# Six of eight superchunks by mask products in the MLP pass of a four-layer graph network

**Trace summary.** How to read it: one execution, slowest core, us unless ns; L and a number is a source line. 1 busy time by engine, 2 the same in 40 slices (tenths; PEclk the granted TensorE clock), 3 DMA queues, 4 the chain that set the end, 5 groups by cost and what they waited for, 6 DMA issues and landing times. The chain is left out here.

```text
span 8381.2 us, 176484 instructions
## 1 busy us (share of the span) xinstructions
PE 6868.8 (82%) x51048; PEld 4996.3 (60%) x51048; DVE 5536.9 (66%) x10388; ACT 1881.6 (22%) x4847; POOL 5697.9 (68%) x5699
## 2 busy tenths in 40 slices
PE   4788867778778738988888789999998699999995
PEld 3677745555555526666666456666666366666663
DVE  9999976666666665555555466666666476666664
ACT  0577723333333310000000211111111211111110
POOL 2212267777777767777777677777777677777777
PEclk9999979999999969999999899999999899999998
DMA  4400026555555524444444434444444344444443
GB/s 184 175 16 16 14 82 152 153 151 152 151 152 150 153 63 136 136 133 130 129 132 130 133 108 125 119 123 120 119 120 118 117 127 122 119 120 121 120 121 85
DMA packets 798777, 1011.06 MB, mean 121 GB/s; under 512 B 354371, under 2 KB 392131, under 8 KB 795812
## 3 DMA queue, kind: packets, MB, share of 16 engines
q1 hardware_dynamic: 502038, 606.66, 23.9%
q0 software_dynamic: 182464, 194.54, 12.8%
q10 hardware_dynamic: 114198, 208.88, 6.6%
HBM read 624.18 MB, written 385.31 MB: 120 GB/s over the span
## 5 line engine op out<-in xcount | busy, mean ns | idle before, releaser
L911 POOL DMA_INDIRECT gat<-node_table,idx x2640 | 2605.9, 987 | 840.7 <-issue 749.1
L911 POOL DMA_INDIRECT gat<-typed_table,idx x2640 | 2572.5, 974 | 868.9 <-issue 747.8
L1955 PE MATMUL ps<-big 128*128 128x320 bf16 x14700 | 2268.9, 306 | 158.6 <-DVE big L1421 106.7
L1955 PE MATMUL ps<-shared,big 128*128 128x320 bf16 x14700 | 2082.3, 300 | 254.1 <-DVE big L1441 199.7
L1955 PEld LDWEIGHTS ps<-shared,big 128*128 128x128 bf16 x14700 | 1426.7, 98 | 931.2 <-DVE big L1441 286.8
L1955 PEld LDWEIGHTS ps<-big 128*128 128x128 bf16 x14700 | 1455.3, 100 | 750.6 <-DVE big L1421 135.5
L1009 ACT COPY dmp<-ps 128x256 f32<-128x256 f32 x1568 | 580.4, 370 | 2576.6 <-PE ps L1973 2555.9
L2019 PE MATMUL ps<-ident,gat 128*128 128x128 f32 x3136 | 619.3, 280 | 483.4 <-DMA gat<-node_table,idx 241.6
L1434 DVE SCALAR_TENSOR_TENSOR picked_nodes<-node_ids,nodes_in_groups,ps 128x320 f32<-128x320 f32 x980 | 529.3, 540 | 672.7 <-PE ps L1955 433.2
L1558 DVE TENSOR_TENSOR_SCAN scn<-flags,scn,ps 128x256 f32<-128x256 bf16 x1176 | 872.7, 742 | 149.0 <-PE ps L2019 147.1
L2019 PEld LDWEIGHTS ps<-ident,gat 128*128 128x128 f32 x3136 | 391.8, 142 | 718.8 <-issue 697.7
(11 more groups left out here) (314 smaller groups left out, 7455.1 us busy)
## 6 DMA issues: line engine op xcount, KB each, us to landing
big<-node_masks SPq DMA_DIRECT2D x686, 320.0 KB
scan_rows<-dmp ACTq DMA_DIRECT2D x784, 256.0 KB
flags<-keep_and_type_rows SPq DMA_DIRECT2D x784, 128.0 KB
node_masks<-big SPq DMA_DIRECT2D x245, 320.0 KB, 2.2
spread_table<-tsl SPq DMA_DIRECT2D x101, 576.0 KB
shared<-spread_table SPq DMA_DIRECT2D x196, 288.0 KB
gat<-node_table,idx POOLq DMA_INDIRECT x2640
gat<-typed_table,idx POOLq DMA_INDIRECT x2640
```

The costliest lines, as they stand in the source:

```text
L911: nc.gpsimd.indirect_dma_start(gat[:, k, g // ST, g % ST, :], None, table[:, :], bass.IndirectOffsetOnAxis(ap=idx[:, k, g:g + 1], axis=0)) ...
L1955: last = nc.tensor.matmul(product_bank(q, n), by[:, tile_of(q, n), a, :], rows[:, t, a, :, :].rearrange("p d b -> p (d b)"), start=a == 0 ...
```

**Starting point.**

| | before |
|---|---|
| median of 3 runs | 8385.47 us |
| the profiled execution, own time | 8382.97 us |
| its span | 8381.2 us |
| PE busy (share of the span) | 6868.8 us (82%) |
| DVE busy | 5536.9 us (66%) |
| ACT busy | 1881.6 us (22%) |
| POOL busy | 5697.9 us (68%) |
| L911 gathers, all passes | 5280, 0.95 us and up each |
| L1955 product matmuls, all passes | 29400 |
| masks stored / loaded, 320 KB each | 245 / 686 |

**Task.**

```python
h = jnp.maximum(_layernorm(x, axis=-1), 0.0)
# L1: one small MLP per edge, then a maximum per destination
xi, xj = x[dst], x[src]
h = jnp.concatenate([xi, xj - xi], axis=-1)
h = jax.nn.relu(h @ W1 + b1)
h = jax.nn.relu(h @ W2 + b2)
out = jax.ops.segment_max(h, dst, num_segments=x.shape[0])
# L2, L3 (twice): msg = h[src] * weight, segment_sum over dst, then dense products
```

**Patch.** In the MLP pass six of eight superchunks get their last group by a product, not four, so two gathers in eight superchunks are left out there. The masks rotate through three tiles instead of two, the products through PSUM banks 7 and 3 instead of bank 7 alone, and the turned scans, which used banks 2 and 3, use bank 2 alone. All six masks are made and stored in the MLP pass; the weighted sum, which made two of its six masks, now loads all six. The third tile lies over rows that are scattered before the pass, so its first mask waits for the scatter.

```diff
-BY_PRODUCT = {1: (0, 2, 4, 6), 2: (0, 1, 2, 4, 5, 6), ...
-TILES = {1: (0, 1, 0, 1), 2: (0, 1, 2, 0, 1, 2), ...
-BANKS = {1: ((7, 0), (7, 0), (7, 0), (7, 0)), ...
+BY_PRODUCT = {1: (0, 1, 2, 4, 5, 6), 2: (0, 1, 2, 4, 5, 6), ...
+TILES = {1: (0, 1, 2, 0, 1, 2), 2: (0, 1, 2, 0, 1, 2), ...
+BANKS = {1: ((7, 0), (3, 0), (7, 0), (3, 0), (7, 0), (3, 0)), ...
-SINGLE_BACK = False
+SINGLE_BACK = True
...
                 since(dve, s_pgt, last_user(q, c, n, TILES))
+                if q == MLP and b == 2 and is_at(s, n):
+                    dve.wait_ge(s_scat, 16 * J)
```

More of the change, by code:

```diff
@@ L80 @@
 TILE_LOADS = 8 + 4
-BY_PRODUCT = {1: (0, 2, 4, 6), 2: (0, 1, 2, 4, 5, 6), 3: (0, 2, 4, 5, 6), 4: (0, 2, 4, 5, 6)}
-TILES = {1: (0, 1, 0, 1), 2: (0, 1, 2, 0, 1, 2), 3: (0, 1, 2, 0, 1), 4: (0, 1, 2, 0, 1)}
-BANKS = {1: ((7, 0), (7, 0), (7, 0), (7, 0)), 2: ((6, 0), (7, 0), (6, 0), (7, 0), (6, 0), (7, 0)),
+BY_PRODUCT = {1: (0, 1, 2, 4, 5, 6), 2: (0, 1, 2, 4, 5, 6), 3: (0, 2, 4, 5, 6), 4: (0, 2, 4, 5, 6)}
+TILES = {1: (0, 1, 2, 0, 1, 2), 2: (0, 1, 2, 0, 1, 2), 3: (0, 1, 2, 0, 1), 4: (0, 1, 2, 0, 1)}
+BANKS = {1: ((7, 0), (3, 0), (7, 0), (3, 0), (7, 0), (3, 0)), 2: ((6, 0), (7, 0), (6, 0), (7, 0), (6, 0), (7, 0)),
          3: ((6, 0), (7, 0), (6, 0), (7, 0), (6, 0)), 4: ((6, 0), (7, 0), (6, 0), (7, 0), (6, 0))}
```

**Forecast.** The TensorE and VectorE chain was to bind the MLP pass: 18.4 us a half round, 0.4 to 0.6 us more a round, 20 to 30 us over 49 rounds, plus some 5 us; 8415 us, range 8375 to 8445.

**Effect.** The edit hardly moved the run time (+0.34%).

The kernel after takes 8413.48 us (median of 8 runs, 8406.0 to 8416.77), the kernel before, run beside it, 8383.4 us (8 runs). The ratio is 1.0034, 95% interval 1.0023 to 1.0045: slower by 30 us, and clear of the spread.

A forecast was written before the change was run, and what follows sets the result against it.

The forecast's parts named there:

- two gathers fewer a round: MLP pass: 26 gathers, not 28, let GpSimd do a round in 33.8 us; 127 us less, not expected to show.
- the distance from one product to the next across the step without a product: MLP pass: 8.04 us between product starts while TensorE waits for VectorE's next mask, counted in each half round.
- The further product steps: MLP pass: two more a half round, each 4.74 us of product and 0.44 us of turning, together 10.36 us.
- the tile that is turned once a round: MLP pass: brings the round's growth from 0.4 to 0.6 us.
- a second product ahead of the first step: Ahead of the MLP pass's first step: one more product there adds some 5 us.
- The weighted sum: Later pass: loses 98 masks on VectorE (80 us busy), gains as many loads, keeps its gathers; counted as nothing.
- One bank for turned scans: MLP pass: shouldn't bind, as ScalarE empties the bank within a step.
- The other side: MLP pass: mask wait overlapped, GpSimd stays the pace, 127 us gained, 8260 us; chance of any faster result 0.14.

**Why the prediction was right in its cause and short in its size.**

**The cause was right, and is shown.** The prediction said that two gathers fewer a round would not pay, because the chain between TensorE and VectorE would then be longer than GpSimd's work in a round of eight superchunks. In a step without a product, TensorE can't start the next product until VectorE has picked the last one, filled, added and made the mask. The gap from one product's start across that step to the next is 8.04 us before and, in the two halves of a round, 8.09 and 8.17 us after. Before, GpSimd's 28 gathers took longer (a round of 36.41 us), so the gap cost nothing; after, TensorE's products and that gap are the round, 37.18 us. Making the mask at the start of VectorE's step, with nothing else changed, brought the kernel after from 8413.5 to 8302.0 us; the same move in the kernel before brought nothing (8382.7 beside 8379.7 us). This pair of runs names the main cause: VectorE's order of work puts the mask behind the pick, and the change moved that order onto the path that sets the end.

**The count of products.** The prediction put halves of a round together, 8.04 us across the gap and 5.18 us for each further product. With five products of eight, the same sum gives 34.5 us for TensorE, under GpSimd's time, so that kernel should be faster than both: it took 8332.0 us with a round of 35.49 us. A cost for each product would have given about 8398 us. Four, five and six products therefore don't lie on a line.

**Terms of the sum.** The forecast of 8415 us is a sum, and the term in it that was mis-sized is the distance from one product to the next across the step without a product. The prediction took 8.04 us, from one such pair in the kernel before, for both halves of a round. After the change it is 8.09 us in one half and 8.17 us in the other, where TensorE waits another 0.38 us before it turns the new superchunk. The further product steps were sized right: 5.18 us forecast, 5.17 measured. So a round, 37.0 us by the prediction with the tile that is turned once a round, took 37.18 us. It grew by 0.76 us where 0.4 to 0.6 were forecast, and the pass grew by 38.7 us where 20 to 30 were forecast. The 5 us forecast for a second product ahead of the first step were 1.1 us: the two products took TensorE 10.87 us instead of 5.58 for one, but before the change it had waited 2.79 us for the first gathers there, and after it the pass's first product started 1.6 us earlier.

**The weighted sum was counted as nothing and became 9 us shorter.** That term was put at nothing because the pass keeps its gathers. It keeps them, but each became a little shorter: 966 ns on average between 3300 and 4500 us before and 958 ns after. With 26 gathers a round and 49 rounds that is 10 us. In the kernel after with the two masks made in the weighted sum again, a gather took 964 ns, and from first to last turning back the pass took 1579.4 us, between the 1572.9 us of the kernel after and the 1584.1 us of the kernel before. So loading these masks instead of making them accounts for 6.5 of these 11.2 us; no run shows where the rest comes from. (The 9 us are counted from the end of the MLP pass, and the stretch ahead of the weighted sum became 2 us longer.) Another 2.8 us came behind the weighted sum; they weren't forecast and are unexplained. That the total, 8413 us, lies so near the forecast of 8415 us is luck: too little for the MLP pass and nothing for a gain in the weighted sum cancelled.

**One bank for turned scans** was forecast not to bind. It is still in the kernel that makes the mask first and took 8302.0 us, and TensorE shows no idle time ahead of the turning back between 1500 and 2700 us of the kernel after.

**DMA traffic.** The stores of the two added masks raise it from 148 to 166 GB/s in the pass. With these two masks not stored but made again in the weighted sum, the round of the MLP pass stayed at 37.18 us at 148 GB/s, and the kernel took 8417.6 us, no faster.

**The other side was priced too low.** It was said that, with the mask wait hidden, the kernel could reach 8260 us (26 gathers at 1.30 us, a round of 33.8). With it hidden the round was 34.73 us and the kernel 8302 us. Two things stand above 33.8 us. The gathers had become slower, 1.027 us on average, not 0.997: 26 x (1.027 + 0.305) is 34.6 us. And TensorE was busy for 34.1 us of each round there, so it could not have kept to 33.8 us either.

The Trainium skill, Perfetto Trace Analysis, section "Identifying the Most-Contended Engine", advises taking the engine with the highest occupancy as the one to optimize, but judging TensorE by its weight loads and its share of peak work, not by its busy matmuls. The trace of the kernel before agrees. All engines (PE, PEld, DVE, ACT, POOL) between 2000 and 2200 us:

```profile
2000.00:2200.00 200.00, 159.06 (x1044) 118.67 (x1044) 128.78 (x258) 67.36 (x180) 153.34 (x154) 0.93 0.57 148
```

TensorE's matmuls are busy for 159 us and GpSimd for 153, which would name TensorE; its weight loads, 119 us, leave GpSimd first. The gaps say the same: GpSimd's are 0.3 us of issue each and never over 0.32 us, TensorE's are mostly waits for gathers. The kernel with five products confirms it, since one gather less and one product more made the round shorter.

**What to carry to other kernels.**

Moving work from a binding engine pays only down to the next chain, and that chain must be summed with its waits, not by busy time: here TensorE's instructions alone would have fitted into the old round (34.1 us busy against 36.41), with its waits for masks they did not (37.18). So before shifting work, look for idle time that today costs nothing, ask whether the order of instructions on the engine behind it causes it, and mend that first. When two limits cross, an intermediate amount can beat both ends, so try it.

**What the runs showed of the hardware.**

**A gather on GpSimd gets longer beside some instructions of VectorE.** A gather takes 0.95 us, but some take 1.0 to 1.6 us. In the timeline of the kernel after, such gathers overlap the mask instruction:

```profile
2009.14 0.82 DVE L1423 TENSOR_TENSOR big<-group_rows,group_ids 128x1280 bf16<-128x1280 f16 x1
2009.38 1.40 POOL L911 DMA_INDIRECT gat<-node_table,idx  x1 [0.30 <-issue]
...
2012.34 0.95 POOL L911 DMA_INDIRECT gat<-node_table,idx  x1 [0.30 <-issue]
...
2019.66 0.81 DVE L1423 TENSOR_TENSOR big<-group_rows,group_ids 128x1280 bf16<-128x1280 f16 x1
2019.73 1.57 POOL L911 DMA_INDIRECT gat<-node_table,idx  x1 [0.30 <-issue]
```

Between 1500 and 2700 us in that kernel, the 247 gathers that overlap a mask take 1.163 us on average and the 593 others 0.964 us. The mask is not alone in this. In the kernel before 67, and in the kernel with five products 125, of the gathers of over 1.0 us in that stretch (137 and 187) overlap no mask but the scan of a superchunk (L1558 of the kernel before, L1560 of the other). In all six traces the gathers of that stretch that overlap neither take 0.97 us at most. The mean over the pass rises with the masks: 0.997 us with four a round, 1.009 with five, 1.027 with six while GpSimd binds. It isn't the DMA traffic: the kernel after has 1.023 us at 166 GB/s and, with the two added masks not stored, at 148 GB/s. And with two masks a round put back into the weighted sum the mean there rose from 958 to 964 ns and the longest gather from 1.20 to 1.61 us.

Between the passes the instructions of VectorE are longer, and the effect is plain. In the kernel before:

```profile
3064.26 3.49 DVE L1687 TENSOR_TENSOR xs<-xs,big 128x3200 f32<-128x3200 f32 x1
3065.19 3.38 POOL L911 DMA_INDIRECT gat<-node_table,idx  x1 [0.30 <-issue]
...
3083.69 7.24 DVE L1343 TENSOR_REDUCE wz<-shared 64x512 f32<-64x2048 f32 x2
3084.19 0.95 POOL L911 DMA_INDIRECT gat<-node_table,idx  x1 [0.30 <-issue]
...
3090.48 3.72 POOL L911 DMA_INDIRECT gat<-node_table,idx  x1 [0.30 <-issue]
3090.96 3.12 DVE L1403 CAST big<-hs 128x3200 bf16<-128x3200 f32 x1
3094.11 5.58 DVE L1406 TENSOR_TENSOR hs<-hs,big 128x3200 f32<-128x3200 f32 x1
3094.51 8.39 POOL L911 DMA_INDIRECT gat<-node_table,idx  x1 [0.30 <-issue]
3099.73 3.04 DVE L1403 CAST big<-hs 128x3200 bf16<-128x3200 f32 x1
```

Two gathers end 0.12 and 0.13 us behind a cast, the second of them after 8.39 us. One beside an operation with two inputs in SBUF takes 3.38 us. Those beside a reduction, which has one input, take 0.95 us. No run took these operations off VectorE, so the mechanism itself wasn't tried. The Trainium skill, SBUF — State Buffer, section "SBUF: two separate sides", says that VectorE and GpSimd share a pair of ports, that one of them holds it for a whole instruction, and that GpSimd can't write its DMA descriptors while VectorE runs an operation in a 2-port mode. The gathers beside the casts agree with that. By the same section an operation with two inputs in SBUF, as the mask, holds the pair only against an operation of GpSimd that reads SBUF. The gathers beside such operations are longer here, and no run shows what a gather reads in that time.

**TensorE's clock rose without speeding up the pass.** In the MLP pass the granted clock between 2000 and 2200 us was 0.93 before and 1.00 after. Before, TensorE went for some stretches to the lower of its two levels (1.2 and 2.4 GHz). One lies behind a wait for a gather of 2.14 us: the granted clock between 2037.7 and 2041.0 us is 0.58, and the twelve matmuls that begin a product (at 2038.63) took 2.69 us, where they take 1.80 us at the full clock. After, TensorE no longer waits for gathers. GpSimd set the round before, without a pause, so the slower matmuls shouldn't have cost anything; no run changed the clock alone. The kernel before with the mask made first had a granted clock of 0.91 there, lower still, and took the same time.
